# A two-layer adaLN/FFN kernel: second-layer additions on VectorE, bias products placed ahead of the tiles, transposes for combined rows, a third output buffer, masks picked by registers

## The diff under test

Seven things are done together. (1) The additions of layer 1 into `acc` (eight dense steps, three combined groups) go from GpSimd to VectorE; a combined group is added straight from PSUM, without ScalarE's copy. (2) The product of the second layer's output bias with the gates, one for each of three groups, gets a PSUM tile and an addition of its own: two stand before the first tile, one at position `US + 5.1`. (3) The 12 products with the identity that turn weighed rows become transposes. (4) `weigh` starts at position 5.0 behind the dense stage's start plus 4, before at 6.5. (5) The tiles' output has three buffers, before two. (6) All three masks are loaded once, and the one for a sequence is picked by a register; before, eight loads fetched one each. (7) The prologue computes its scores twice, in two banks; VectorE scans the one straight from PSUM, ScalarE copies the other, and the selection by kind takes two operations for four. Some loads share a semaphore. The counts of dummy matmuls, `WARM = [52, 14, 10, 62]`, are unchanged.

```diff
@@ -82,7 +82,7 @@
     "w16l": 3.4,
     "w16h": 1.7,
     "raw": 2.6,
-    "weigh": 6.5,
+    "weigh": 5.0,
     "moe": 2.2,
 }
 LAG = 3
@@ -170,7 +171,7 @@
         gTb = sb("gTb", [E, N])
         onesb = sb("onesb", [128, 128], BF16)
         mg = sb("mg", [128, B * 257])
-        maskt = mg[:, :].bitcast(BF16).rearrange("p (b n) -> p b n", b=B)
+        maskt = mg[:, 0:3 * 257].bitcast(BF16).rearrange("p (k n) -> p k n", k=3)
         gbc = mg[:, 0:B * 2 * D].rearrange("p (b n) -> p b n", b=B)
         w1c = sb("w1c", [D, A])
         cst = sb("cst", [128, 2 + 2 * B])
@@ -471,18 +475,19 @@
         M0 = [4.0 * max(s for s in range(NS0) if STEPS[s][2] == g) + 10 for g in range(NG)]
         MO = UD + 4.0
         WP = [MO + AT["weigh"] + 1.7 * i for i in range(TA)]
+        BP = [US - 0.46, US - 0.44, US + 5.1]
         for g in range(NG):
             terms.append((M0[g] + after("x2a", g), "x2", g))
         for g in range(GA):
-            terms.append((WP[4 * g + 3] + AT["moe"] + 0.2, "moe", g))
+            terms.append((WP[4 * g + 3] + AT["moe"] + 0.8, "moe", g))
         terms.sort(key=lambda x: x[0])
         where = {(k, v): i for i, (_, k, v) in enumerate(terms)}
         ys = [i for i, (_, k, _) in enumerate(terms) if k == "y"]
 
         def in_tmp(i):
 
-            gated = terms[i][1] == "y"
-            return (s_tmp if gated else s_tma), sum((k == "y") == gated for _, k, _ in terms[:i + 1])
+            mine = terms[i][1]
+            return (s_tmp if mine == "y" else s_tma), sum(k == mine for _, k, _ in terms[:i + 1])
 
         gslot = {ti: j for j, ti in enumerate(ys)}
 
@@ -531,7 +536,8 @@
         for i in range(NTL):
             misc.append((tpos(i), ("t", i), (t_xl, i + 1)))
         for g in range(GA):
-            misc.append((WP[4 * g] + AT["moe"], ("moe", g), in_tmp(where[("moe", g)])))
+            misc.append((WP[4 * g] + AT["moe"], ("moe", g), (s_acc, where[("moe", g)] + 1)))
+            misc.append((BP[g], ("b2", g), (s_ab, g + 1)))
         misc.sort(key=lambda x: x[0])
         HOLD = {"xa": 4.5, "nb": 1.6, "moe": 7.5, "bis": 1.8, "rk": 2.0}
         mb, held = {}, [(-1e9, None), (-1e9 + 1, None)]
@@ -765,13 +771,8 @@
             def fn(act):
                 if i >= NTMP:
                     act.wait_ge(s_acc, i - NTMP + 1)
-                if kind == "moe":
-                    act.wait_ge(t_moe, 4 * v + 4)
-                    src = bank[mb[("moe", v)][0]]
-                else:
-                    act.wait_ge(m_x2T, v + 1)
-                    src = bank[mb[("x2T", v)][0]]
-                act.activation(tmp[:, i % NTMP, :], src[:, :], ACT.Copy).then_inc(s_tma, 1)
+                act.wait_ge(m_x2T, v + 1)
+                act.activation(tmp[:, i % NTMP, :], bank[mb[("x2T", v)][0]][:, :], ACT.Copy).then_inc(s_tma, 1)
             return fn
 
         def add(i, kind, v):
@@ -787,12 +788,37 @@
                 eng.tensor_tensor(a, a, tmp[:, i % NTMP, :], ALU.add).then_inc(s_acc, 1)
             return fn
 
+        def add_moe(i, g):
+
+            def fn(dve):
+                dve.wait_ge(t_moe, 4 * g + 4)
+                dve.wait_ge(s_ab, g + 1)
+                dve.wait_ge(s_acc, i)
+                a = acc[:, g * 512:g * 512 + 512]
+                dve.tensor_tensor(a, a, bank[mb[("moe", g)][0]][:, :], ALU.add).then_inc(s_acc, 1)
+            return fn
+
+        def add_b2(g):
+
+            def fn(dve):
+                dve.wait_ge(t_b2, g + 1)
+                dve.wait_ge(s_acc, max(done0[g], where[("x2", g)] + 1))
+                a = acc[:, g * 512:g * 512 + 512]
+                dve.tensor_tensor(a, a, bank[mb[("b2", g)][0]][:, :], ALU.add).then_inc(s_ab, 1)
+            return fn
+
+        for g in range(GA):
+            at("dve", BP[g] + 0.02, add_b2(g))
+
         for i, (pos, kind, v) in enumerate(terms):
             if kind == "y":
                 at("dve", pos, gated(i, v))
+            elif kind == "x2":
+                at("act", pos + AT["copied"], copied(i, kind, v))
             else:
-                at("act", pos + AT["copied"], copied(i, kind, v))
-            if i + 1 in done0.values():
+                at("dve", pos + 0.05, add_moe(i, v))
+                continue
+            if i + 1 in done0.values() or (kind == "y" and v >= NS0):
                 at("dve", pos + 0.05, add(i, kind, v))
             else:
@@ -954,33 +980,23 @@
             load_sem(name)
         for g in range(NG):
             load_sem(f"x{g}")
-        for b in range(B):
-            load_sem(f"mask{b}")
+        load_sem("mask")
 
         def load_x(eng, g):
             eng.dma_start(acc[:, g * 512:g * 512 + 512], t["xT"][:, g * 512:g * 512 + 512]).then_inc(ld[f"x{g}"], 16)
-
-        def load_mask(eng, b):
-            r = eng.value_load(tyr[0:1, b:b + 1], min_val=0, max_val=2)
-            eng.dma_start(maskt[:, b, :], t["maskt"][bass.ds(r, 1), :, :].rearrange("a p c -> p (a c)"))\
-                .then_inc(ld[f"mask{b}"], 16)
 
         def sp_loads(sp):
             sp.dma_start(w1c[:, :], t["w1c"]).then_inc(ld["c0"], 16)
             load_x(sp, 0)
             load_x(sp, 1)
-            sp.wait_ge(ld["ids"], 16)
-            for b in range(0, B, 2):
-                load_mask(sp, b)
+            sp.wait_ge(ld["x0"], 16)
+            sp.dma_start(maskt[:, :, :], t["maskt"].rearrange("k p c -> p k c")).then_inc(ld["mask"], 16)
             load_w(0)(sp)
             sp.dma_start(xtm[:, :, 0:D], t["xtm"]).then_inc(ld["xtm"], 16)
 
         def pool_loads(pool):
             pool.wait_ge(t_zm, 1)
             pool.dma_start(selr[0:B, :], t["sel"]).then_inc(ld["sel"], 16)
-            pool.wait_ge(ld["ids"], 16)
-            for b in range(1, B, 2):
-                load_mask(pool, b)
 
         def sp_loads2(sp):
             sp.dma_start(bitc[:, :], t["bitc"]).then_inc(ld["bitc"], 16)
@@ -1054,6 +1070,16 @@
         at("sp", 14, sp_scales)
 
         EB = [0, 1, 2, 3, 4, 5, 4, 5]
+        kinds = {}
+
+        def mask_kind(eng, name, b):
+
+            if name not in kinds:
+                held = [eng.alloc_register(name=f"k_{name}_{i}") for i in range(B)]
+                eng.wait_ge(ld["ids"], 16)
+                eng.reg_load(held, tyr[0:1, 0:B])
+                kinds[name] = [eng.snap(r, donate=True, min_val=0, max_val=2) for r in held]
+            return bass.ds(kinds[name][b], 1)
 
         def warm(pe, n):
 
@@ -1068,13 +1094,15 @@
                 pe.wait_ge(ld[f"x{g}"], 16)
                 last = pe.matmul(bank[0][g * A:g * A + A, :], w1c[:, :], acc[:, g * 512:g * 512 + 512], start=True, stop=True)
             last.then_inc(p_at, 1)
+            mask_kind(pe, "pe", 0)
             warm(pe, WARM[1])
             pe.wait_ge(p_v, 1)
             pe.wait_ge(p_th, 1)
-            for p in range(2):
-                last = pe.matmul(bank[4][0:B, 0:S], vz[:, p * B:p * B + B], attn[:, p * S:p * S + S],
-                                 start=(p == 0), stop=(p == 1))
-            last.then_inc(p_sc, 1)
+            for o in (bank[4], bank[6]):
+                for p in range(2):
+                    last = pe.matmul(o[0:B, 0:S], vz[:, p * B:p * B + B], attn[:, p * S:p * S + S],
+                                     start=(p == 0), stop=(p == 1))
+                last.then_inc(p_sc, 1)
             warm(pe, WARM[2])
             pe.wait_ge(ld["ident"], 16)
             pe.wait_ge(p_row, 1)
@@ -1090,7 +1118,7 @@
                     pe.wait_ge(p_m, 1)
                     pe.wait_ge(ld["sel"], 16)
                     pe.wait_ge(ld["identb"], 16)
-                pe.wait_ge(ld[f"mask{b}"], 16)
+                    pe.wait_ge(ld["mask"], 16)
                 if b == 5:
                     pe.wait_ge(p_col, 1)
                 if b >= 6:
@@ -1099,7 +1127,8 @@
                 sl = selr[:, b * 128:b * 128 + 128]
                 pe.matmul(o, sl, mh.unsqueeze(1).to_broadcast([128, 2, S]), start=True, stop=False)
                 pe.matmul(o, sl, ml.unsqueeze(1).to_broadcast([128, 2, S]), start=False, stop=False)
-                pe.matmul(o, identb[:, :], maskt[:, b, 0:512], start=False, stop=True).then_inc(p_pm, 1)
+                pe.matmul(o, identb[:, :], maskt[:, mask_kind(pe, "pe", b), 0:512].rearrange("p a n -> p (a n)"),
+                          start=False, stop=True).then_inc(p_pm, 1)
             return fn
 
         def pooled(b):
@@ -1195,10 +1225,15 @@
             act.wait_ge(ld["c1"], 16)
             act.wait_ge(p_at, 1)
             act.activation(attn, bank[0][:, :], ACT.Tanh, bias=b1c[:, :]).then_inc(p_th, 1)
-            act.wait_ge(p_col, 1)
+            act.wait_ge(p_off, 1)
+            act.wait_ge(p_sc, 2)
+            act.activation(rows, bank[6][0:B, 0:S], ACT.Copy).then_inc(p_row, 1)
+            act.activation(cl[:, :], bank[6][0:B, 0:S], ACT.Identity, bias=off_t[:, 2:3]).then_inc(p_row, 1)
 
         def act_exponent(i):
             def fn(act):
+                if i == 0:
+                    act.wait_ge(p_col, 1)
```

(93 more changed lines are left out.)

## The computation

```python
# layer 0: masked pooling (the mask kind, 0 to 2, is chosen for each sequence), then 8 gated experts
scores = einsum('bsa,a->bs', tanh(hidden @ W1 + b1), v)
mask = where(pt == 0, l <= j, where(pt == 1, l >= j, l != j))
p = softmax(where(mask, scores[:, None, :], NEG_INF), axis=-1)
pooled = einsum('bjl,bld->bjd', p, hidden) / sum(mask, axis=-1)
h = gelu(x @ w1 + b1); y = h @ w2 + b2; x = x + sum_over_experts(gates * y)
# layer 1: per-sequence adapter and layer norm, then a top-2 mixture of 8 experts
w, idx = top_k(softmax(xn @ gate_w), 2)                  # cw: normalized weights
out_e = gelu(xn @ w1[e] + b1[e]) @ w2[e] + b2[e]
x = x + sum_over_experts(cw * out_e) + adapted           # residual included
```

## Baseline

| | us |
|---|---|
| median of 3 runs | 361.75 |
| the profiled execution, its own time | 360.03 |
| its span, first to last instruction | 357.8 |
| TensorE busy (share of the span) | 340.0 (95%) |
| VectorE busy | 243.8 (68%) |
| ScalarE busy | 237.6 (66%) |
| GpSimd busy | 182.9 (51%) |
| TensorE idle from 231.9 to 235.3, four gaps (0.24, 0.51, 0.32 for tile loads, 0.82 before the first tile's product) | 1.89 |
| additions into `acc` on GpSimd, 43 of 1310 ns | 56.3 |
| an addition into `acc` on VectorE (4 in layer 0), median | 0.69 |
| weighing on VectorE (L1866), shortest and longest of 12 | 0.35 and 1.99 |
| the first identity product of a group in the chain, and the others | 0.42 and 0.22 |
| wait of GpSimd for the last tile's store before the first gather | 24.7 |

### Its profile

How to read it: one execution, slowest core, us unless ns; L and a number is a source line. 1 busy time by engine, 2 the same in 40 slices (tenths; PEclk the granted TensorE clock), 3 DMA queues, 4 the chain that set the end, 5 groups by cost and what they waited for, 6 DMA issues and landing times. The chain is left out here.

```text
span 357.8 us, 7233 instructions
## 1 busy us (share of the span) xinstructions
PE 340.0 (95%) x2150; PEld 198.7 (56%) x2150; DVE 243.8 (68%) x718; ACT 237.6 (66%) x423; POOL 182.9 (51%) x182
## 2 busy tenths in 40 slices
PE   8998999999999999999899989989989999999982
PEld 6666654444444445455364454458979996444440
DVE  1457647877745776978887867357998975475681
ACT  2456567777777665767768557767778887756560
POOL 6599898400003665626866837710333300688854
PEclk9999999999999999999999999999999999999998
DMA  7949952430007665245545400122334224621211
GB/s 201 292 84 350 404 200 74 151 95 0 0 22 211 140 128 155 59 96 139 156 116 128 74 9 29 60 79 66 104 103 133 77 62 122 165 75 45 67 44 59
DMA packets 47599, 40.93 MB, mean 114 GB/s; under 512 B 7122, under 2 KB 41666, under 8 KB 47434
## 3 DMA queue, kind: packets, MB, share of 16 engines
q1 hardware_dynamic: 44776, 36.12, 35.6%
q0 software_dynamic: 1760, 3.71, 3.6%
q10 hardware_dynamic: 1026, 0.65, 0.6%
HBM read 28.80 MB, written 11.67 MB: 113 GB/s over the span
## 5 line engine op out<-in xcount | busy, mean ns | idle before, releaser
L719 DVE SCALAR_TENSOR_TENSOR l<-bank,h 128x512 f16<-128x512 f32 x118 | 80.2, 683 | 25.0 <-ACT h L707 23.0
L787 POOL TENSOR_TENSOR acc<-acc,tmp 128x512 f32<-128x512 f32 x43 | 56.3, 1310 | 72.5 <-DVE tmp L760 60.1
L695 ACT ACTIVATE bank<-bank,b1f 128x512 f32<-128x512 f32 x80 | 52.9, 661 | 56.9 <-PE bank L612 56.8
L661 PE MATMUL bank<-h,w 128*128 128x512 f32 x160 | 81.7, 592 | 0.0
L707 ACT ACTIVATE h<-bank 128x512 f16<-128x512 f32 x108 | 64.3, 595 | 2.7 <-PE bank L651 0.3
L695 ACT ACTIVATE h<-bank,b1f 128x512 f32<-128x512 f32 x80 | 55.0, 688 | 10.2 <-PE bank L612 9.7
L610 PE MATMUL bank<-xh,whl 128*128 128x512 f16 x128 | 48.5, 379 | 0.8 <-DVE l L719 0.6
L612 PE MATMUL bank<-xh,whl 128*128 128x512 f16 x128 | 48.5, 379 | 0.0
L611 PE MATMUL bank<-xl,whl 128*128 128x512 f16 x128 | 48.5, 379 | 0.0
L1853 POOL DMA_INDIRECT whl<-sorted_out,idx x24 | 23.1, 964 | 31.0 <-DMA sorted_out<-yo 24.7
L688 ACT ACTIVATE bank<-bank,b1f 128x256 f32<-128x256 f32 x76 | 30.7, 444 | 10.1 <-PE bank L589 8.0
(11 more groups left out here) (221 smaller groups left out, 659.3 us busy)
## 6 DMA issues: line engine op xcount, KB each, us to landing
Gs<-gates SPq DMA_DIRECT2D x40, 256.0 KB, 5.2
wraw<-in_w SPq DMA_DIRECT2D x16, 512.0 KB, 3.9
sorted_in<-zer SPq DMA_DIRECT2D x14, 448.0 KB, 6.3
wraw<-sorted_in SPq DMA_DIRECT2D x19, 128.0 KB, 2.3
sorted_out<-yo SPq DMA_DIRECT2D x19, 128.0 KB, 2.1
first<-in_xtm SPq DMA_DIRECT2D x1, 1024.0 KB, 8.4
mg<-in_gbc SPq DMA_DIRECT2D x8, 128.0 KB
w<-in_w SPq DMA_DIRECT2D x8, 128.0 KB, 2.3
```

Of the source, the lines that this page charges most:

```text
L661: pe.matmul(o[:, :], w2[:, e, j * 128:j * 128 + 128], h32[:, nfull[u] % NH, :], start=(c == 0), stop=(c == 3))\
L695: act.activation(o, bank[u % 4][:, :], ACT.Gelu if layer else ACT.Gelu_apprx_tanh, bias=b1f[layer][:, e * 4 + c:e * 4 + c + 1], scale=1.0 ...
L719: dve.scalar_tensor_tensor(l16[:, slot(u), :], bank[u % 4][:, :], HS, h16[:, slot(u), :], ALU.mult, ALU.subtract).then_inc(s_lo, 1)
L787: eng.tensor_tensor(a, a, tmp[:, i % NTMP, :], ALU.add).then_inc(s_acc, 1)
```

## A guess before measuring

The prediction took TensorE to bound the kernel. Its terms, 1.8 + 1.3 + 1.1 + 0.6 - 0.4 - 0.3 = 4.1 us gained, with some 0.6 more from bank waits, gave 357.0 us, range 353.8 to 360.5.

## On the chip

New time over old: 0.9899, so faster.

The changed kernel took 358.05 us (median of 11 executions; ten of them from 356.9 to 359.5, one of 2003.6) against 361.65 us for the kernel before on the same chips: 3.6 us less, ratio 0.9899, interval 0.9868 to 0.9929. The profiled execution took 359.5 us, its span is 357.0 us.

What follows compares the result with a forecast made beforehand.

Steps and rivals of the forecast that it cites:

- The bound: TensorE bounds the kernel, busy 340.0 of 357.8 us, and in the last dense stage without a gap but for one.
- the bank waits: In the last dense stage, bank waits that split off from the identity products: some 0.6 us more gained.
- The end: After the last product, GpSimd's addition of 1.26 us becomes one of 0.69 on VectorE: 0.6 us less.
- The transposes: In the last dense stage, twelve identity products of 0.22 us each take half as transposes: 1.3 us less.
- The bias products: Three leave the last dense stage (3.15 us); two cost 0.5 before the tiles, the third 0.9 among them: 1.8 gained.
- The wait for a slow weighing: In the last dense stage, TensorE's 1.05 us wait for a weighing goes with GpSimd's additions on VectorE: 1.1 us less.
- Weighing moved 1.5 positions forward: Weighing reaches VectorE before the gathered rows, and a high/low split queued behind it comes late: 0.3 us lost.
- The prologue: VectorE's chain is some 1.3 us shorter, but exponents stand behind 62 dummy matmuls and added score products: 0.4 us lost.
- The third buffer: The third output buffer for the tiles relieves engines that don't bound the kernel: nothing gained.
- The strongest way to a slower kernel: VectorE's eleven additions and gather waits delay splits 1 us at several steps; prologue loses its microsecond: 363.5 us; slower by over 1%: 0.06.

## Review

### Why the prediction came close, and which terms were off

The main cause of the 3.6 us gain is the end of the kernel: the last addition into the accumulator went from GpSimd to VectorE. With that one addition put back, the changed kernel took 360.43 us instead of 358.05, 2.4 more; alone in the kernel before it gained 2.6 (359.44 against 362.06). The second cause is the transposes: with products in their place the kernel took 359.75 us, 1.7 more. Two parts gave back some of this: the place of the bias products and the early weighing.

The forecast of 357.0 us missed by 1.05 us, but that closeness is in part luck. Its steps added to 4.7 us and the traces, with the clock set aside, to 4.2, and in between errors cancel: the end was worth 1.7 more than forecast, the bias products 0.9 less, the weighing 1.0 less and layer 0 lost 0.3 more.

- **The bound.** TensorE as the bound in the last stage held: this stage went from 49.8 to 45.0 us between the last tile's and the last product, by the records of both profiles. Of these 4.8 us the bias products that left are 3.15 and the transposes 1.3; the wait for a weighing grew by 0.2; the 0.6 left over are the bank waits, as foretold.
- **The end, foretold at 0.6 less: the term that was most in error.** It counted durations alone, 1.26 us on GpSimd against 0.69 on VectorE. Measured: 2.4. With that addition on GpSimd, its queue was drained only 4.1 us behind it, at 357.5 us, while the store had landed by 356.1, so the program's end waited for GpSimd. In the changed kernel, with that queue drained at 346.5 us, the end follows the store.
- **The transposes, 1.3 less.** Right in mechanism and size: one record of 0.11 us in place of two with 0.22, twelve times, and 1.7 us measured.
- **The bias products, 1.8 less: mis-sized.** Their 3.15 us left the last stage. But ahead of the tiles the way to the first tile grew by 1.0 us, not 0.5, as each product's bank stays held until VectorE has added it, and TensorE waited 0.45 us for that. The tile stage grew by 1.3 us, not 0.9. Net 0.9 gained against the kernel before, by the traces. Put late instead, two beside the last tiles and one behind them, they went with a kernel 1.6 us faster (356.47 us), 0.7 of it in the trace.
- **The wait for a slow weighing, 1.1 less.** This wait went: the second operation of all twelve weighings took 0.35 us, where GpSimd's additions had stretched single ones to 1.42 and 1.99. "GPSIMD Engine Reference" of the Trainium skill, section "1. Specifications", says that GpSimd's SBUF interface is shared with VectorE's instructions with two SBUF inputs; the trace agrees. But another wait of 1.27 us for a weighing came in its place, for a different reason (next step), so TensorE gained nothing here.
- **Weighing moved 1.5 positions forward, 0.3 lost.** The mechanism was right, the trace shows more: VectorE stood 3.56 us for gathered rows, since these landed 4.99 us after the issue, and TensorE 1.27. Back at the old position the wait was gone, the last stage was 0.7 us shorter and the kernel took 357.5 us; 0.55 less is within the scatter of medians.
- **The prologue, 0.4 lost.** With the old prologue whole the kernel took 358.03 us: neither gain nor loss can be read. That the shorter VectorE chain would gain nothing behind 62 dummy matmuls was right: the row maxima were ready at 14.01 us and the products for the exponents began at 15.60; with 40 dummies the changed kernel took 356.67 us. What the forecast didn't see stands later in layer 0: TensorE's wait for a bank of the pooled rows grew from 1.18 to 2.16 us. Ahead of the operation it waits for, VectorE splits pooled rows into high and low parts; with GpSimd at another place in its queue, preparing weights, these two operations took 1.78 us instead of 0.79.
- **The third buffer, nothing.** With two buffers 358.71 us: nothing that can be read.
- **The strongest way to a slower kernel** had VectorE's additions delay TensorE at several steps. They didn't. With seven of the eight additions of the dense steps put back on GpSimd the kernel took 367.42 us, since the additions are one ordered chain and a combined group's, on VectorE, then stands 6.46 us behind one in GpSimd's queue.

Each part was undone by itself, and in different sets of executions, so the differences need not add up. What stays open is why the same wait of 2.2 us is followed by half clock in some executions and not in others.

### What to carry to other kernels

Look at what ends last beside the last store: an operation on GpSimd close to the end cost 1.8 us more than its duration difference, and one line mends it. Look too at what GpSimd runs beside an operation of VectorE that others wait for: a small shift of one queue against the other made the same two splits take 0.79, 1.42 or 1.78 us, and an experiment that shifts a queue can remove one collision and make another, so read its trace before calling the theory refuted. Price a moved product at the place it goes to, with the bank it holds and the addition that frees it; idle time at a stage's start was worth less here than it looked. Move a chain of ordered additions to another engine whole, and when a chain gets shorter, try fewer of the dummy matmuls that stand behind it.

### What the runs showed of the hardware

- GpSimd's queue took 4.4 us to drain after its last addition in the kernel before, 4.1 in the changed kernel with that addition put back, and 4.8 after a gather in the changed kernel, where VectorE's drain was over 0.03 us behind its own last operation.
- Beside work of GpSimd single operations of VectorE took several times as long: a weighing's second operation (128x128, two inputs from SBUF) 1.42 and 1.99 us instead of 0.35, its first (one input and a scalar for each row) up to 1.76 instead of 0.27, a split of 128x256 1.14 instead of 0.50. Not every overlap did this: beside another operation of GpSimd at 30.21 us the splits took their 0.29 and 0.50.
- TensorE's clock fell to 1.2 GHz for 3 to 7 us in all profiled executions but two: at about 34 us, behind the wait for the pooled rows' bank; at about 237 us, at the tiles' start, in seven of the ten executions with two bias products there, in which TensorE then stood idle in two pieces of together 0.8 to 1.2 us, and in none of the four without; once at 18 us behind 1.9 us of idle time; and once at 338 us behind 5.9 us. It did not always fall behind the same gap: at about 34 us it fell in five of the eight executions in which that wait was 2.2 us, and in none of the six in which it was 1.2 to 1.8 us. Such a fall costs up to half its length, 1.7 to 3.4 us, and makes executions of one kernel differ by as much. "TensorE: Matmul & The Clock Gate" of the Trainium skill, "Part 1: The HAM clock gate", says that the rate follows how busy the array has been and that the same kernel differs from run to run; these traces agree. With the gap at 32 us down to 1.2 and the bias products gone from the tiles' start, six executions had clocks of 0.995 to 1.0.
- A gather of 128 rows landed 2.6 us after its issue in the median of the kernel before and 2.8 in that of the changed kernel, but 4.99 us after it there at the place where gate loads of 256 KB each were queued at the same time (five issued from 308.4 us on). That these loads are the cause was not tried.
